# A graph network on one core: the counting row of the gather passes in PSUM, the one-hot in two halves

### Which function is being tuned?

```python
# GGNN, two layers
trans = einsum('nh,tdh->tnd', h, edge_W[l])
agg   = segment_sum(trans[edge_type, src], dst)
h     = relu(gru_cell(agg, h, ...))
# MPNN
msgs  = relu([x[src], edge_state, g] @ Wm1.T + bm1) @ Wm2.T + bm2
agg   = segment_sum(msgs, dst) / max(degree, 1)
```

### Which lines change?

At the start of each pass VectorE copies the counting row into the last 64 columns of PSUM banks 5 and 7. The one-hot becomes two instructions, each for 64 of the 128 window columns, that read the counting row from there. One of the two product windows moves from bank 7 to bank 4.

```diff
+HP = P // 2
...
-                wp = [PS[:, 6, 0:P], PS[:, 7, 0:P]]
+                wp = [PS[:, 6, 0:P], PS[:, 4, 0:P]]
+                count = PS[:, 5:8:2, HW_:512]
...
-                        first = 0
+                        V.tensor_copy(count, iota_row[:].rearrange("p (a n) -> p a n", a=2)).then_inc(chain, 1)
+                        first = 1
                         if not rest:
                             V.memset(acc[:], 0.0).then_inc(chain, 1)
-                            first = 1
-                            dve.wait_ge(chain, first)
-                        else:
+                            first = 2
+                        dve.wait_ge(chain, first)
+                        if rest:
                             dve.wait_ge(dsts_in, 32 if weighted else 16)
...
-                                oh = V.scalar_tensor_tensor(
-                                    out=OH[:, s % 2], in0=over(dst_of[:, ds(g[s] * GC, GC)], P), scalar=itm[:, s, 0:1],
-                                    in1=rows(iota_row[:], GC), op0=ALU.subtract, op1=ALU.is_equal)
+                                for a in range(2):
+                                    oh = V.scalar_tensor_tensor(
+                                        out=OH[:, s % 2, :, a * HP:(a + 1) * HP], in0=over(dst_of[:, ds(g[s] * GC, GC)], HP),
+                                        scalar=itm[:, s, 0:1], in1=rows(count[:, a, :], GC), op0=ALU.subtract, op1=ALU.is_equal)
```

### What does the profiler show before the change?

How to read it: one execution, slowest core, us unless ns; L and a number is a source line. 1 busy time by engine, 2 the same in 40 slices (tenths; PEclk the granted TensorE clock), 3 DMA queues, 4 the chain that set the end, 5 groups by cost and what they waited for, 6 DMA issues and landing times. The chain is left out here.

```text
span 12626.0 us, 167508 instructions
## 1 busy us (share of the span) xinstructions
PE 6103.5 (48%) x61543; PEld 5172.1 (41%) x61544; DVE 5296.5 (42%) x6502; ACT 1481.8 (12%) x4112; POOL 5178.9 (41%) x6039
## 2 busy tenths in 40 slices
PE   4666689953232333322222222777996233433343
PEld 3333389932222222222222222776996233332333
DVE  7888878842111111111111112997886321222123
ACT  3666500000000000000000000220000000000000
POOL 1111100004676666666666764001000356565655
PEclk7777799976565666656655666558997566666666
DMA  1000132221221111111111111662221112121222
GB/s 40 0 0 0 16 85 82 86 91 63 56 57 42 55 54 54 52 54 43 42 44 42 45 42 41 260 260 96 92 92 54 45 52 67 54 60 56 61 58 57
DMA packets 323302, 804.88 MB, mean 64 GB/s; under 512 B 157396, under 2 KB 196094, under 8 KB 303518
## 3 DMA queue, kind: packets, MB, share of 16 engines
q1 hardware_dynamic: 148126, 429.92, 10.2%
q0 software_dynamic: 153216, 312.49, 9.5%
q10 hardware_dynamic: 21888, 61.54, 1.2%
HBM read 721.60 MB, written 81.99 MB: 64 GB/s over the span
## 5 line engine op out<-in xcount | busy, mean ns | idle before, releaser
L974 POOL DMA_INDIRECT ggnn_edges_G<-trans_d,ggnn_edges_rid x3136 | 3144.8, 1003 | 953.5 <-issue 934.0
L1066 PE MATMUL ggnn_edges_PS<-ggnn_edges_OH,ggnn_edges_G 128*128 128x128 f32 x6272 | 1109.5, 332 | 3122.0 <-issue 1859.7
L1066 PEld LDWEIGHTS ggnn_edges_PS<-ggnn_edges_OH,ggnn_edges_G 128*128 128x128 f32 x6272 | 1018.8, 244 | 3221.8 <-issue 3221.6
L974 POOL DMA_INDIRECT mpnn_edges_G<-msg_d,mpnn_edges_rid x1568 | 1580.1, 1008 | 517.9 <-issue 500.7
L1033 DVE TENSOR_TENSOR acc<-acc,ggnn_edges_PS 128x128 f32 x224 | 64.6, 288 | 2965.1 <-DMA gcn_edges_wgt<-wgt_d 2124.6
L1050 PE MATMUL mpnn_edges_PS<-wt_late,mpnn_edges_at 128*128 128x256 f32 x1568 | 527.1, 502 | 881.9 <-issue 445.9
L616 ACT ACTIVATE prep_OJF<-prep_OJ,prep_fld 128x98 bf16<-128x98 bf16 x3136 | 851.1, 371 | 574.0 <-DVE prep_OJ L672 574.0
L1050 PEld LDWEIGHTS mpnn_edges_PS<-wt_late,mpnn_edges_at 128*128 128x128 f32 x1568 | 396.4, 260 | 997.6 <-issue 468.6
L820 PE MATMUL prep_PS<-prep_OJF,prep_OHr 128*128 128x490 bf16 x1582 | 581.7, 550 | 229.3 <-DVE prep_OHr L699 229.3
L1066 PE MATMUL mpnn_edges_PS<-mpnn_edges_OH,mpnn_edges_G 128*128 128x128 f32 x3136 | 454.8, 297 | 425.2 <-issue 297.7
L1021 DVE TENSOR_TENSOR mpnn_edges_G<-mpnn_edges_G,mpnn_edges_PS 128x1792 f32<-128x1792 f32 x112 | 226.3, 2021 | 1012.9 <-DMA mpnn_edges_G<-msg_d,mpnn_edges_rid 676.9
(11 more groups left out here) (444 smaller groups left out, 10080.9 us busy)
## 6 DMA issues: line engine op xcount, KB each, us to landing
ba_rows<-slot_d SPq DMA_DIRECT2D x50, 3136.0 KB
HB<-slot_d SPq DMA_DIRECT2D x50, 1568.0 KB
heads_rows<-slot_d SPq DMA_DIRECT2D x50, 1568.0 KB
ggnn_edges_G<-trans_d,ggnn_edges_rid POOLq DMA_INDIRECT x3136
mpnn_edges_at<-in_edge_attr SPq DMA_DIRECT2D x112, 448.0 KB
trans_d<-gcn_edges_tb ACTq DMA_DIRECT2D x49, 512.0 KB, 2.7
trans_d<-ggnn_edges_tb ACTq DMA_DIRECT2D x49, 512.0 KB
mpnn_edges_G<-msg_d,mpnn_edges_rid POOLq DMA_INDIRECT x1568
```

What stands on the lines that cost most here:

```text
L974: pool.indirect_dma_start(G[:, s, c, :], None, table, bass.IndirectOffsetOnAxis(ap=rid[:, s, c:c + 1].bitcast(U32), axis=0)).then_inc(gath ...
L1066: mm = pe.matmul(wp[s % 2], G[:, s, c, :], OH[:, s % 2, c, :], start=c == 0, stop=c == GC - 1)
```

### What were the times without the change?

| | before |
|---|---|
| median of three runs | 12600.58 us |
| the profiled execution: time / span | 12627.77 us / 12626.0 us |
| mean granted TensorE clock | 0.686 |
| PE busy | 6103.5 us (48%) |
| VectorE busy | 5296.5 us (42%) |
| GpSimd busy | 5178.9 us (41%) |
| ScalarE busy | 1481.8 us (12%) |
| gathers of the ggnn passes, first to last start | 2971.3 to 7771.3 us |
| gathers of the mpnn pass, first to last start | 9930.5 to 12569.6 us |

### Faster or slower?

Run time went up by 3.8%.

The changed kernel takes 13059.32 us (median of 8 runs, 13047.35 to 13064.93); the kernel before, on the same chip, 12565.89 us (8 runs). The ratio is 1.0383, with a 95% interval of 1.037 to 1.0397: **3.8% slower**, some 490 us. The profiled execution took 13065.35 us, its span is 13063.5 us.

The account below looks back on a forecast made before the run. GpSimd's gather descriptors were taken to pace most of each chunk in the ggnn and mpnn passes. Of 271 us of stretching, 215 were the one-hots'; about two thirds, 140 us, would reach the end: 12460 us, range 12340 to 12565.

Parts of the forecast that it names:

- The one-hot holds GpSimd's descriptors up: ggnn and mpnn passes: a descriptor beside the SBUF one-hot lasts 2.60 us against 0.95 undisturbed; a PSUM source costs nothing.
- 215 of 271 us of stretching: Gather descriptors: 271 us above the median length in all, four fifths of it, some 215 us, estimated as the one-hots'.
- the fifth that was put down to the stages: Gather descriptors: the rest of the 271 us, blamed on the stages' own operations with two SBUF sources, expected to stay.
- VectorE's second instruction: One-hot split in two: an estimated 0.1 us per item where items are worked off in a row, below 35 us.
- Two thirds of the gain, 140 us: Whole kernel: about 140 of the 215 us reach the end, giving 12460 us; the rest goes into longer slot waits.
- the late slots: GpSimd before an item: waits up to 18 us for free slots, said to come from gathers landing late.
- one wait of 18 us: GpSimd's wait for free slots, given as up to 18 us, where a faster GpSimd would only wait longer.
- The strongest way to the slow side: Passes paced by late landings, not descriptors: waits eat the gain, second instruction remains, about 12640 us; chance of slower 0.05.

### Why was the prediction wrong?

The prediction was 12460 us, faster; the kernel became 3.8% slower, 13059 us. The main cause, shown by two runs on one chip: with a one-hot of a single instruction, a counting row in SBUF takes the time of before (ratio 1.0002) and a counting row in PSUM takes 2.8% more (1.0276). So what costs the time is the loss of the very thing that the change took away, VectorE's holding up of GpSimd: with gathers that nothing interrupts, GpSimd stood still before an item for 2388 us in sum where it had been 1708.

- *The one-hot holds GpSimd's descriptors up, because both its sources lie in SBUF; from PSUM it does not.* Right. The mean gather fell from 1003 and 1008 to 949 and 946 ns. The Trainium skill, "SBUF — State Buffer", section "Who interferes with whom", says that a VectorE instruction with two SBUF inputs contends with a GpSimd instruction that reads SBUF, and one with at most one SBUF input, outside the modes that use both ports, does not; the trace agrees: 2.60 us for a descriptor beside the SBUF one-hot, 0.94 us beside the PSUM one.
- *215 of 271 us of stretching can be had.* Right, even low: 266 us went, so almost nothing of the fifth that was put down to the stages stayed.
- *VectorE's second instruction costs below 35 us, an estimated 0.1 us per item.* A little low: two halves take 2.21 us where one took 2.08, and VectorE's time for the one-hots grew by 39 us. Whether the halves add to the loss in another way is open: the ratio with halves is 1.0383, with one instruction 1.0276, but on another chip, whose time before is 1.6% longer.
- *Two thirds of the gain, 140 us, reach the end; the rest is lost because GpSimd, which waits up to 18 us for slots, only waits longer there.* Here it failed, and with it the forecast. Three things were wrong. First, the late slots were put down to gathers that land late; yet in the wait that was read (18.40 us, to 6081.95) the DMA traffic had ended within two microseconds of the last descriptor, and what was late is TensorE. The arrow "DMA" behind the wait had been inferred, and TensorE's rows, matmuls one by one 2 to 3.5 us apart, stood in the same timeline and were not read. Second, one wait of 18 us stood for all, where the same trace had 1708 us of them in sum, some 1160 without the waits at the heads of the passes. Third, the wait was taken to be a thing that could grow by the gain at most. It grew by 680 us, two and a half times the gain, and with it fewer items were finished while gathers ran: 127 of 336 additions fell into a wait of GpSimd before, 176 after.
- *The strongest way to the slow side: late landings pace the passes, 12640 us.* Waits were the right kind of end, but the chance was 0.05, the reason was again the landings, and the loss of 40 us was a twelfth of the measured 493, since it let the waits eat the gain and no more.

What shows that the interruption itself is the good, and not something else about the one-hot: with the changed kernel left as it is and 1.61 us of useless work put on GpSimd in the middle of each item, the time fell to 12014 us, 4.6% under that of before; with 0.86 us it fell to 12479 us, 2.3% under that of before on its chip. Nor does the loss need the one-hots' reading of PSUM: with two halves that read SBUF, which brought a third of the stretching back, the kernel was still 2.6% slower. And with half of TensorE's products left out the changed kernel took 12684 us, at gathers as long as ever: part of what GpSimd waits for is TensorE's work.

How much it helps depends on where the interruption lies and how long it is, not on the sum alone: 98 us in short pieces beside half one-hots gave 2.6% over before, 222 us and more beside whole one-hots gave the time of before, and 290 us in the middle of the items gave 2.3% under it.

Open is what in the chip makes TensorE slow. In the slow stretches it starts its instructions at multiples of 0.70 us, at a granted clock of 0.5, the lower of the two levels (1.2 GHz); but in the kernel with the long pause 28 matmuls took 6 us at 0.51. It is not TensorE's own state alone: a branch of SyncE, which took 45 ns in the median before, took 702 after, and again 45 with the long pause. It is not the traffic of the moment either, since the slowness goes on for 16 us after the last gather, some 14 of them with no DMA at all, which looks like something queued that has to drain; no run shows what. Whether the recording of instructions and DMA packets has a part in it can't be told, as there is no run without it.

### What carries over to other kernels?

An engine that is held up is not always a loss: before freeing the engine that runs ahead, see what the engine behind it does while the first runs freely. Read the rows of every engine in the stretch where slots come free late, and believe an inferred releaser only if that engine or transfer was busy until then. Add up all waits of a kind before one of them stands for the rest. Where an engine issues in a row and another crawls meanwhile, a short pause in the issuing engine is a cheap test, and here was worth more than the change.

### What did the runs show of the hardware?

- A VectorE operation with two SBUF sources of 2.08 us stretched a gather's descriptors from 0.95 to up to 2.79 us; two in a row of 1.15 us each held GpSimd up far less (98 us in sum against 267), although together they take longer.
- Under a steady row of gathers, one each 1.25 us, TensorE can fall into a state where 24 matmuls of 128x128 in f32 take 58 us; in the stretch shown it left it 16 us after the gathers ended. Register instructions of VectorE and SyncE take 0.70 or 1.40 us in that state (SyncE's branch 702 ns in the median, 45 before). With 1.61 us of pause in 14 gathers the ggnn passes had 3 waits for slots, apart from the first, of 56.9 us in all.
- Results can lag behind the issue of their matmuls by far more than the profile's modelled ends: the last matmul of one product was issued by 6080.91 us, and its addition, which waited for nothing else, began at 6116.67.
